# One tile load issued before two stores, and new instruction orders on all engines, in a vision-tower kernel on eight cores

## What was changed

Load 23 is moved in SyncE's list from behind the stores of feed 0 to ahead of them. The lists of VectorE, TensorE, ScalarE and GpSimd are permuted within what the data allow; no real step is added or dropped. The zero products rise from 109 to 117, and their places and sizes differ. The diff is cut to the load, the VectorE and TensorE steps around the last loads, and the starts of the TensorE and GpSimd lists.

```diff
     ("load_wqkv",), ("load_biases",), ("load_full",), ("load", 0), ("load", 1), ("load", 2), ("load", 3), ("load", 4),
...
-    ("load", 19), ("load", 20), ("load", 21), ("load", 22), ("send", 0, 0), ("send", 0, 1), ("load", 23),
+    ("load", 19), ("load", 20), ("load", 21), ("load", 22), ("load", 23), ("send", 0, 0), ("send", 0, 1),
     ("send", 1, 0), ("send", 1, 1), ("send", 2, 0), ("send", 2, 1), ("send", 3, 0), ("send", 3, 1), ("send", 4, 0),
     ("send", 4, 1),
 )
...
 DVE_ORDER = (
...
-    ("reduce", 19, 1), ("join_out", 0), ("reduce", 20, 0), ("reduce", 20, 1), ("reduce", 21, 0), ("reduce", 21, 1),
-    ("maxima", 4), ("maxima", 5), ("norm1", 6), ("reduce", 22, 0), ("reduce", 22, 1), ("reduce", 23, 0),
-    ("reduce", 23, 1), ("high_part", 1, 4), ("context", 4), ("low_part", 1, 4), ("norm1", 7), ("maxima", 6),
+    ("join_out", 0), ("reduce", 20, 0), ("reduce", 20, 1), ("reduce", 21, 0), ("reduce", 21, 1), ("maxima", 4),
+    ("reduce", 22, 0), ("reduce", 22, 1), ("norm1", 6), ("reduce", 23, 0), ("reduce", 23, 1), ("maxima", 5),
+    ("high_part", 1, 4), ("high_part", 1, 5), ("context", 4), ("low_part", 1, 4), ("norm1", 7), ("maxima", 6),
...
 PE_ORDER = (
     ("warm", 4), ("turn_cw",), ("coefficients0",), ("idle", 3, 8), ("queries_keys",), ("idle", 3, 8),
-    ("token_matrix",), ("idle", 3, 3), ("lane_matrix",), ("idle", 3, 9), ("sum_rows", 0, 0), ("coefficients1", 0),
-    ("idle", 3, 6), ("sum_rows", 0, 1), ("idle", 3, 3), ("coefficients1", 1), ("idle", 3, 8), ("coefficients1", 2),
...
+    ("token_matrix",), ("idle", 3, 9), ("lane_matrix",), ("idle", 3, 10), ("coefficients1", 0), ("sum_rows", 0, 0),
+    ("idle", 3, 9), ("sum_rows", 0, 1), ("coefficients1", 1), ("idle", 3, 10), ("coefficients1", 2), ("bases",),
...
-    ("turn_probs", 4), ("project_lo", 1, 0), ("project_lo", 1, 1), ("project_lo", 1, 2), ("idle_into", 1, 1),
-    ("hidden", 1, 5), ("weigh", 4), ("turn_phat", 6), ("sum_rows", 7, 0), ("sum_rows", 7, 1), ("project_hi", 1, 3),
-    ("project_lo", 1, 3), ("turn_probs", 5), ("scores", 6), ("turn_u", 4), ("idle_into", 1, 1), ("weigh", 5),
+    ("project_hi", 1, 2), ("sum_rows", 6, 1), ("project_hi", 1, 0), ("turn_probs", 4), ("project_lo", 1, 0),
+    ("project_lo", 1, 1), ("project_lo", 1, 2), ("idle_into", 1, 1), ("hidden", 1, 5), ("weigh", 4),
+    ("sum_rows", 7, 0), ("turn_phat", 6), ("sum_rows", 7, 1), ("project_hi", 1, 3), ("project_lo", 1, 3),
...
 POOL_ORDER = (
-    ("fill",), ("p_into_u", 0), ("root1", 0), ("scale_p", 0), ("root1", 1), ("p_into_u", 1), ("scale_p", 1),
-    ("mix_w0",), ("mix_bias",), ("p_into_u", 2), ("root1", 2), ("scale_p", 2), ("mix_w1",), ("root1", 3),
+    ("fill",), ("root1", 0), ("scale_p", 0), ("p_into_u", 0), ("root1", 1), ("scale_p", 1), ("mix_bias",),
+    ("p_into_u", 1), ("mix_w0",), ("root1", 2), ("scale_p", 2), ("mix_w1",), ("root1", 3), ("scale_p", 3),
...
```

More of the change, by code:

```diff
@@ L136 @@
     ("centre",), ("reduce", 0, 0), ("reduce", 1, 0), ("reduce", 2, 0), ("reduce", 3, 0), ("reduce", 4, 0),
[L137 to L140, removed]
@@ L141 @@
-    ("context", 2), ("context", 3), ("reduce", 15, 0), ("norm2", 2), ("norm2", 3), ("reduce", 16, 0),
-    ("reduce", 17, 0), ("reduce", 18, 0), ("reduce", 18, 1), ("norm1", 4), ("norm1", 5), ("reduce", 19, 0),
-    ("reduce", 19, 1), ("join_out", 0), ("reduce", 20, 0), ("reduce", 20, 1), ("reduce", 21, 0), ("reduce", 21, 1),
-    ("maxima", 4), ("maxima", 5), ("norm1", 6), ("reduce", 22, 0), ("reduce", 22, 1), ("reduce", 23, 0),
-    ("reduce", 23, 1), ("high_part", 1, 4), ("context", 4), ("low_part", 1, 4), ("norm1", 7), ("maxima", 6),
@@ L146 @@
[L146 to L155, removed]
+    ("reduce", 5, 0), ("norm1", 0), ("reduce", 6, 0), ("centre_basis",), ("norm1", 1), ("reduce", 7, 0),
@@ new lines @@
+    ("maxima", 0), ("maxima", 1), ("stack_g2",), ("reduce", 8, 0), ("reduce", 9, 0), ("reduce", 10, 0), ("norm1", 2),
+    ("reduce", 11, 0), ("context", 0), ("context", 1), ("norm1", 3), ("maxima", 2), ("stack_f",), ("norm2", 0),
+    ("norm2", 1), ("reduce", 12, 0), ("maxima", 3), ("reduce", 13, 0), ("reduce", 14, 0), ("context", 2),
+    ("context", 3), ("reduce", 15, 0), ("norm2", 2), ("norm2", 3), ("reduce", 16, 0), ("reduce", 17, 0),
+    ("reduce", 18, 0), ("reduce", 18, 1), ("norm1", 4), ("norm1", 5), ("reduce", 19, 0), ("reduce", 19, 1),
@@ new lines @@
+    ("join_out", 0), ("reduce", 20, 0), ("reduce", 20, 1), ("reduce", 21, 0), ("reduce", 21, 1), ("maxima", 4),
+    ("reduce", 22, 0), ("reduce", 22, 1), ("norm1", 6), ("reduce", 23, 0), ("reduce", 23, 1), ("maxima", 5),
+    ("high_part", 1, 4), ("high_part", 1, 5), ("context", 4), ("low_part", 1, 4), ("norm1", 7), ("maxima", 6),
+    ("scale_p", 7), ("context", 5), ("low_part", 1, 5), ("norm2", 4), ("norm2", 5), ("maxima", 7), ("context", 6),
+    ("join_out", 1), ("norm2", 6), ("context", 7), ("high_part", 2, 0), ("high_part", 2, 1), ("low_part", 2, 0),
@@ new lines @@
+    ("low_part", 2, 1), ("high_part", 2, 2), ("low_part", 2, 2), ("high_part", 2, 3), ("high_part", 2, 4),
+    ("low_part", 2, 3), ("norm2", 7), ("high_part", 2, 5), ("low_part", 2, 4), ("low_part", 2, 5),
+    ("high_part", 3, 0), ("scale_u", 7), ("high_part", 3, 1), ("low_part", 3, 0), ("low_part", 3, 1),
+    ("high_part", 3, 2), ("low_part", 3, 2), ("high_part", 3, 3), ("low_part", 3, 3), ("high_part", 3, 4),
+    ("join_out", 2), ("low_part", 3, 4), ("high_part", 3, 5), ("low_part", 3, 5), ("high_part", 4, 0),
@@ L156 @@
+    ("low_part", 4, 0), ("high_part", 4, 1), ("low_part", 4, 1), ("high_part", 4, 2), ("low_part", 4, 2),
+    ("high_part", 4, 3), ("low_part", 4, 3), ("high_part", 4, 4), ("low_part", 4, 4), ("high_part", 4, 5),
+    ("low_part", 4, 5), ("join_out", 3), ("join_out", 4),
 )
@@ L158 @@
     ("warm", 4), ("turn_cw",), ("coefficients0",), ("idle", 3, 8), ("queries_keys",), ("idle", 3, 8),
-    ("token_matrix",), ("idle", 3, 3), ("lane_matrix",), ("idle", 3, 9), ("sum_rows", 0, 0), ("coefficients1", 0),
-    ("idle", 3, 6), ("sum_rows", 0, 1), ("idle", 3, 3), ("coefficients1", 1), ("idle", 3, 8), ("coefficients1", 2),
-    ("bases",), ("idle", 3, 1), ("sum_rows", 1, 0), ("sum_rows", 1, 1), ("idle", 3, 3), ("turn_basis",),
-    ("idle", 7, 1), ("idle", 3, 1), ("idle", 7, 1), ("gram_basis",), ("turn_phat", 0), ("idle", 3, 2), ("idle", 7, 4),
@@ L163 @@
[L163 to L177, removed]
@@ L178 @@
-    ("scores", 4), ("scores", 5), ("project_hi", 1, 2), ("sum_rows", 6, 0), ("sum_rows", 6, 1), ("project_hi", 1, 0),
-    ("turn_probs", 4), ("project_lo", 1, 0), ("project_lo", 1, 1), ("project_lo", 1, 2), ("idle_into", 1, 1),
-    ("hidden", 1, 5), ("weigh", 4), ("turn_phat", 6), ("sum_rows", 7, 0), ("sum_rows", 7, 1), ("project_hi", 1, 3),
-    ("project_lo", 1, 3), ("turn_probs", 5), ("scores", 6), ("turn_u", 4), ("idle_into", 1, 1), ("weigh", 5),
-    ("project_hi", 1, 4), ("turn_phat", 7), ("apply_g2", 4), ("turn_probs", 6), ("turn_u", 5), ("project_lo", 1, 4),
@@ new lines @@
+    ("idle", 3, 9), ("sum_rows", 0, 1), ("coefficients1", 1), ("idle", 3, 10), ("coefficients1", 2), ("bases",),
+    ("idle", 3, 2), ("sum_rows", 1, 0), ("sum_rows", 1, 1), ("turn_phat", 0), ("idle", 3, 1), ("turn_basis",),
+    ("idle", 7, 1), ("idle", 3, 1), ("idle", 7, 5), ("gram_basis",), ("idle", 3, 1), ("turn_phat", 1), ("scores", 0),
+    ("idle", 3, 2), ("scores", 1), ("idle", 3, 1), ("idle", 7, 1), ("idle", 3, 2), ("turn_probs", 0), ("idle", 7, 1),
+    ("turn_probs", 1), ("weigh", 0), ("fold_f",), ("sum_rows", 2, 0), ("sum_rows", 2, 1), ("weigh", 1),
@@ new lines @@
+    ("idle", 3, 2), ("idle", 7, 4), ("idle", 3, 3), ("sum_rows", 3, 0), ("idle", 7, 1), ("turn_phat", 2),
+    ("sum_rows", 3, 1), ("turn_u", 0), ("idle", 7, 2), ("scores", 2), ("idle", 7, 1), ("turn_u", 1), ("idle", 7, 1),
+    ("apply_g2", 0), ("idle", 7, 3), ("apply_g2", 1), ("idle", 7, 1), ("add_resid", 0), ("idle_into", 0, 1),
+    ("turn_phat", 3), ("turn_probs", 2), ("idle_into", 0, 2), ("scores", 3), ("idle_into", 0, 4), ("weigh", 2),
+    ("idle_into", 0, 1), ("turn_uhat", 0), ("turn_uhat", 1), ("turn_probs", 3), ("idle_into", 0, 2), ("hidden", 0, 0),
@@ new lines @@
+    ("hidden", 0, 1), ("idle_into", 0, 2), ("weigh", 3), ("idle_into", 0, 3), ("hidden", 0, 2), ("idle_into", 0, 1),
+    ("turn_u", 2), ("turn_u", 3), ("idle_into", 0, 1), ("hidden", 0, 3), ("project_hi", 0, 0), ("apply_g2", 2),
+    ("apply_g2", 3), ("sum_rows", 4, 0), ("project_lo", 0, 0), ("project_hi", 0, 1), ("project_lo", 0, 1),
+    ("hidden", 0, 4), ("idle_into", 0, 1), ("project_hi", 0, 2), ("hidden", 0, 5), ("sum_rows", 4, 1),
+    ("sum_rows", 5, 0), ("project_hi", 0, 3), ("project_lo", 0, 2), ("project_lo", 0, 3), ("turn_uhat", 2),
@@ new lines @@
+    ("sum_rows", 5, 1), ("turn_uhat", 3), ("project_hi", 0, 4), ("idle_into", 0, 1), ("project_lo", 0, 4),
+    ("project_hi", 0, 5), ("project_lo", 0, 5), ("hidden", 1, 0), ("hidden", 1, 1), ("add_resid", 1),
```

(58 more changed lines are left out.)

## The computation

```python
pooled = x.reshape(Bb, Cc, n, K, n, K).sum(axis=(3, 5))           # x 64x12x224x224, K 16, n 14
h = jnp.einsum('bcij,ce->bije', pooled, channel_weights)          # 64 x 196 x 192
qkv = jnp.einsum('bnd,de->bne', layernorm(h), W_qkv) + b_qkv
attn = softmax(jnp.einsum('bqd,bkd->bqk', q, k) / sqrt(192))
h = h + jnp.einsum('bqk,bkd->bqd', attn, v)
W0, b0, W1, b1 = w_fc * C0, b_fc * c0b, w_proj * C1, b_proj * c1b # masks mixed from alpha_e, alpha_r
h = h + gelu(layernorm(h) @ W0.T + b0) @ W1.T + b1                # hidden width 768
```

## Baseline

| | before |
|---|---|
| time, median of 2 runs | 110.37 us (108.24 and 112.49) |
| time of the profiled execution | 107.7 us |
| its span, first to last instruction (slowest core, core 2) | 105.9 us |
| spans of the eight cores | 103.9 to 105.9 us |
| mean granted TensorE clock of core 2 | 0.987 |
| TensorE products busy | 97.5 us (92%) |
| TensorE weight loads busy | 87.0 us (82%) |
| VectorE busy | 78.4 us (74%) |
| GpSimd busy | 54.5 us (51%) |
| ScalarE busy | 50.5 us (48%) |
| moved by DMA | 22.42 MB, mean 212 GB/s |

### One profiled run, no edit

One profiled execution on the slowest core, in us unless ns is written; L12 is line 12 of the kernel. 1 busy time (PEld: TensorE's weight loads), 2 busy tenths in 40 slices (PEclk: granted clock), 3 DMA queues, 4 the chain that ended last, 5 costly groups with the idle time before them and its releaser, 6 DMA issues.

```text
span 105.9 us, 2123 instructions; the slowest of 8 cores (103.9 to 105.9 us)
## 1 busy us (share of the span) xinstructions
PE 97.5 (92%) x758; PEld 87.0 (82%) x758; DVE 78.4 (74%) x175; ACT 50.5 (48%) x129; POOL 54.5 (51%) x127
## 2 busy tenths in 40 slices
PE   5999999999999989899999996999999999999930
PEld 3369999999989678889979895878889899999920
DVE  1212776586995699889999999968889378979840
ACT  4020020002337050266894719999855993475620
POOL 7940000006939124999999999997199730300000
PEclk9999999999999999999999999999999999999995
DMA  3889999999999999999999999970000120003102
GB/s 73 186 211 291 325 301 307 320 339 326 231 253 416 381 305 330 308 335 350 341 320 322 351 325 374 288 185 14 0 0 6 49 65 0 0 0 118 40 22 60
DMA packets 5129, 22.42 MB, mean 212 GB/s; under 512 B 623, under 2 KB 1711, under 8 KB 5118
## 3 DMA queue, kind: packets, MB, share of 16 engines
q1 hardware_dynamic: 5092, 22.19, 66.4%
q10 hardware_dynamic: 26, 0.09, 0.5%
HBM read 21.08 MB, written 1.20 MB: 210 GB/s over the span
## 4 chain that ended last, share of the span: by engine, by line
POOL 29%; DMA 25%; PE 20%; SPq 8%; issue 6%; DVE 4%; ACT 3%; ACTq 0%; POOLq 0%
DMA xs<-x 25%; PE ps L618 18%; POOL h_lo L1142 9%; SPq L452 6%; POOL inv_std L1108 4%; DVE pooled L532 3%; POOL inv_std L1132 3%; POOL w_f L1096 2%; POOL phat_split L429 1%; POOL phat_split L426 1%; POOL phat_tok L418 1%; POOL uhat_split L440 1%; ACT L1021 1%; POOL phat_split L427 1%; POOL uhat_split L444 1%
## 5 line engine op out<-in xcount | busy, mean ns | idle before, releaser
L532 DVE TENSOR_REDUCE pooled<-xs 128x98 f32<-128x1568 f32 (+1 forms) x30 | 42.7, 1451 | 10.9 <-DMA xs<-x 10.9
L618 PE MATMUL ps<-nothing 128*128 128x120 f32 (+1 forms) x226 | 36.3, 299 | 1.3 <-POOL nothing L1055 1.3
L618 PEld LDWEIGHTS ps<-nothing 128*128 128x128 f32 x226 | 29.7, 194 | 4.0 <-issue 2.3
L618 PE MATMUL ps<-h_hi,w_parts 128*128 128x392 f32 (+1 forms) x90 | 23.1, 325 | 0.0
L618 PE MATMUL ps<-h_lo,w_parts 128*64 128x392 f32 (+3 forms) x60 | 17.5, 315 | 0.0
L1021 ACT ACTIVATE h_f<-ps 128x392 f32<-128x392 f32 (+1 forms) x30 | 12.8, 437 | 7.1 <-PE ps L618 5.3
L618 PEld LDWEIGHTS ps<-h_hi,w_parts 128*128 128x128 f32 x90 | 15.0, 190 | 0.8 <-ACT h_hi L1023 0.2
L1123 POOL TENSOR_TENSOR u_split<-p_tok,zero 98x48 fp32r<-98x48 f32 x8 | 2.2, 274 | 22.1 <-ACT p_tok L962 22.1
L1142 POOL TENSOR_TENSOR h_lo<-h_f,h_hi 128x392 fp32r<-128x392 f32 x10 | 10.2, 1045 | 0.3 <-ACT h_hi L1023 0.3
L618 PEld LDWEIGHTS ps<-h_lo,w_parts 128*64 128x64 f32 (+1 forms) x60 | 9.6, 162 | 0.5 <-POOL h_lo L1142 0.2
L1132 POOL TENSOR_TENSOR inv_std<-var,minus_half 98x2 f32<-98x2 f32 x8 | 6.2, 782 | 5.6 <-DVE var L581 5.1
(11 more groups left out here) (127 smaller groups left out, 151.8 us busy)
## 6 DMA issues: line engine op xcount, KB each, us to landing
xs<-x SPq DMA_DIRECT2D x24, 784.0 KB, 25.9
out<-out_a SPq DMA_DIRECT2D x3, 196.0 KB, 2.1
w0t<-wfc SPq DMA_DIRECT2D x1, 576.0 KB, 23.0
w_f<-wproj SPq DMA_DIRECT2D x1, 576.0 KB, 27.0
wqkv_sb<-wqkv SPq DMA_DIRECT2D x1, 432.0 KB, 4.7
out<-out_b SPq DMA_DIRECT2D x3, 98.0 KB, 3.8
out<-out_a SPq DMA_DIRECT2D x2, 98.0 KB, 1.8
out<-out_b SPq DMA_DIRECT2D x2, 49.0 KB, 2.5
```

Source lines behind the costliest of these rows:

```text
L532: dve.tensor_reduce(pooled[:, g, at], xs[:, g % XBUFS, at], AX.X, ALU.add).then_inc(reduced, 1)
L618: return pe.matmul(o, a, b, start=start, stop=stop)
```

## Measured

Run time went up by 1.7%.

| | before | after |
|---|---|---|
| median | 107.94 us (10 runs) | 109.58 us (11 runs) |
| ratio, 95% interval | 1 | 1.0166 [1.0118, 1.0214] |
| span of the profiled execution | 105.9 us | 107.5 us |
| spans of the eight cores | 103.9 to 105.9 us | 105.5 to 107.5 us |
| granted TensorE clock, by core | 0.987 to 1.000 | 0.987 to 0.996 |

The change made the kernel slower by 1.7%, about 1.8 us. (The median of two shown further up, 110.37 us, held one execution at 112.49 us that fell in a disturbed state; the ratios and their intervals leave such executions out.)

A forecast was written before the change was run, and what follows sets the result against it. Where the change acts, the kernel goes from waiting for x to being bound by TensorE, from 70 us on. From 108.0 us, 0.7 of 1.07 us was taken off, added zero products counting nothing: 107.3 us, range 106.2 to 109.0 us.

The forecast's parts named there:

- The step that failed: TensorE's list, mostly first third: the eight added zero products fill time when TensorE waits for data anyway, counted as nothing.
- The way to the other side: First images: moved zero products and long GpSimd steps delay feeds some 2.5 us, giving 110.5 us; over 2% slower: chance 0.05.
- The load: Load 23, issued at 66.16 us behind the first store: moved ahead, its tile lands well before 72.6 us, saving VectorE 0.30 us.
- The gain of 0.7 us from a sooner last reduction: VectorE's last reduction ends 0.30 + 0.77 = 1.07 us sooner; 0.7 us of that reaches the kernel's end.
- TensorE has little slack there: TensorE's own slack in the 20 us behind the last reduction is only 0.30 + 0.13 = 0.43 us.

## Looking back

### Why the prediction was wrong

The prediction was 107.3 us with a range of 106.2 to 109.0 us; the kernel took 109.58 us, slower by 1.66% [1.18%, 2.14%] and not faster by 0.7 us. That it stayed within 2%, to which the prediction gave a chance of 0.85, was luck: the gain it counted did not come, and a cost came that it had put at nothing.

**The main cause is more zero products in TensorE's list ahead of the work of the first images.** Zero products are products of zeros whose result nobody reads. Ahead of the product that makes the basis, which the scores of the first images need, there are 54 instead of 45. With nine of them taken out of the changed kernel there and nothing else done, it took 108.25 us instead of 109.58 us, 1.3 of the 1.8 us. With nine put into the kernel before, in the same stretch of its own list, that kernel became slower by 0.99% [0.62%, 1.36%]. The nine move TensorE's list by 2.0 us. In the changed kernel the basis product starts at 26.8 us instead of 24.4 us (0.4 us of it was there before the first changed step and differs from trace to trace), the scores of image 0 start 1.7 us later, and the first store 1.5 us later. The lag is then carried to the end: from the first to the last store both kernels take the same time, 37.6 and 37.8 us.

**The step that failed** is that the eight added zero products, lying mostly in the first third "where TensorE waits for data anyway", were counted as nothing. They do lie ahead of the first store, all eight of them. But TensorE waited for nothing in the first third. Its timeline has no wait between 10 and 29 us on any core, before or after, since the 45 zero products had already filled the time. One more zero product in a queue without a wait costs its whole length, 0.22 us each here (2.0 us / 9), and eight of them make the 1.8 us. That the queue was full could have been read beforehand: the page before shows TensorE busy for nine tenths or more in each slice of the first third but the first. Where among the first images they stand was not varied: the runs took out or added nine ahead of the basis product only.

**The way to the other side.** The prediction named as its strongest rival that new positions of zero products and of long GpSimd steps delay the first images, with feeds 2.5 us later and 110.5 us. The first half of it is what happened, with 1.5 us at the first store. For GpSimd's steps no run shows a cost. It had no term in the sum, and being slower by over 2% only a chance of 0.05.

**The load.** That the last tile would land earlier and save VectorE's wait of 0.30 us was right, and it was worth nothing: with the load alone moved the kernel took 107.74 us, ratio 0.9991 [0.9951, 1.0030].

**The gain of 0.7 us from a sooner last reduction** is the second step that failed. The prediction had the last reduction end 1.07 us sooner and took 0.7 us of that for the kernel's time. With the load moved and the reduction of tile 22 put ahead of the norm of image 6 in the kernel before, VectorE ended its reductions 1.37 us sooner (72.59 against 73.96 us), and the time stayed (ratio 1.0032 [0.9993, 1.0072]). VectorE then waited 0.56 us for the next sums, which TensorE makes at their place in its list. In the changed kernel itself the last reduction ended only 0.18 us sooner, as the whole list had moved back. The prediction had seen that TensorE has little slack there. It should have followed that through: an engine whose list is full passes nothing on. Nor was it bound by TensorE alone: without the eight zero products behind the first feed TensorE waited for data instead, and the ratio was 1.0001 [0.9943, 1.0060].

**Open** is the rest. With 45 zero products ahead of the basis product the changed kernel is at 1.0041 [1.0000, 1.0081] of the time before, and with VectorE's centring of the basis put back ahead of a reduction as well at 1.0024 [0.9978, 1.0069], so that it may be nothing or up to 0.9 us. In the profiled executions of these two the first store is where it was before (64.28 and 64.05 us against 64.20 us), and the stretch to the last one takes 37.9 us instead of 37.6 us. If something is left, it may lie there, in the new order of the last feeds. No run took that order apart.

**The granted clock** was no part of the loss. In the traces before, after and with nine zero products put in it was 1.00 over the first 98 us on every core, the upper of the two levels, 2.4 GHz. Nine more zero products bought no clock, since none was missing. It did fall in one place: without the eight zero products behind the first feed it was 0.57 on two cores between 74 and 78 us, after TensorE had been busy for 7.46 and 7.38 of 8 us (7.82 and 7.73 us in the kernel before). The Trainium skill ("TensorE: Matmul & The Clock Gate", What's actually happening) has an idle TensorE at 1.2 GHz. The trace shows such a level too, 0.51 of the full clock on core 7 between 76 and 78 us, but on an engine that had been idle for only 0.62 of the 8 us before 74 us. No kernel without any zero products was run here.

### What to carry to other kernels

Work that only keeps an engine busy is free as long as a wait stands behind it, and costs its full length from then on. Count it by stage, ahead of each product that others wait for, and look in the timeline for the wait that it should fill. If there is none, take some out, and read the granted clock afterwards. Look at this on every core: here two of eight cores still waited for transfers where the others were bound by the list. Before counting a gain on one engine, look whether the next step that uses it stands in a full in-order list; if so, the gain turns into a wait of the first engine.

### What the runs showed of the hardware

A product of zeros in fp32 (two matrix instructions, 128x128 weights, 120 columns) took 0.22 us of TensorE's queue at a granted clock of 1.00 (nine added moved the basis product by 2.0 us, to 19.68 from 17.68 us behind the first real product, on all eight cores within 0.02 us). Eight such products removed between 65 and 85 us moved the steps there by 0.4 us at most, and TensorE then waited for data. With the nine added to the kernel before, the basis product, the scores of image 0 and "fold_f" all shifted by one and the same 1.74 us. The Trainium skill states in "TensorE: Matmul & The Clock Gate" (Architectural detail) that TensorE's queue can pull weight loads ahead of running products, while VectorE and ScalarE are strictly first in, first out. In these traces weight loads do overlap products (the page of the kernel after counts 88.4 us of them beside 99.6 us of products), and no real product was seen to overtake zero products ahead of it.
